# Score banks taken in two halves, weights issued ahead of the second mask, and first-batch vector work in another order

**Trace summary.** The page is one execution under the profiler, slowest core; times in us unless marked ns, Lnnn a source line. Parts: engine busy times, 40 slices in busy tenths (PEclk is TensorE's granted clock), DMA queues, the critical chain, the costliest instruction groups (busy, mean ns, idle before and its releaser), DMA issues.

```text
span 3939.9 us, 116923 instructions
## 1 busy us (share of the span) xinstructions
PE 3846.7 (98%) x51940; PEld 1792.0 (45%) x51972; DVE 3188.6 (81%) x5911; ACT 2138.2 (54%) x3304; POOL 352.5 (9%) x464
## 2 busy tenths in 40 slices
PE   5799999999999999999999999999999999999998
PEld 2344444444444444444444444444444444444444
DVE  5677889887889888889888889887889888888865
ACT  3454555555555555555555556554555555556543
POOL 0000110000010000010000010000010000010000
PEclk8999999999999999999999999999999999999999
DMA  3012211112211122211122211122211122211100
GB/s 118 16 46 61 61 39 39 49 57 61 61 38 40 48 58 61 61 34 45 46 59 61 61 34 45 46 60 61 61 34 45 45 61 61 56 39 41 33 18 23
DMA packets 220791, 194.95 MB, mean 49 GB/s; under 512 B 145328, under 2 KB 179840, under 8 KB 220032
## 3 DMA queue, kind: packets, MB, share of 16 engines
q1 hardware_dynamic: 220288, 187.48, 17.3%
HBM read 136.33 MB, written 17.54 MB: 39 GB/s over the span
## 4 chain that ended last, share of the span: by engine, by line
PE 89%; DVE 5%; DMA 2%; ACT 2%; issue 1%; POOL 1%; SPq 0%; POOLq 0%; DVEq 0%; ACTq 0%
PE M L374 39%; PE O L560 10%; PE S L408 6%; PE S L617 6%; PE O L633 6%; PE O L421 5%; PE O L575 5%; PE M L476 3%; PE O L439 3%; PE M L463 2%; PE O L651 1%; DVE PG L1175 1%; PE M L396 1%; DMA t_rows<-z 1%; DMA g<-t_rows 1%
## 5 line engine op out<-in xcount | busy, mean ns | idle before, releaser
L374 PE MATMUL M<-hT,W 128*32 128x512 f32 x6144 | 704.8, 596 | 4.1 <-ACT hT L774 1.7
L734 ACT ACTIVATE PP<-S,reach 128x1024 f32<-128x1024 f32 x504 | 543.5, 1112 | 188.8 <-PE S L408 120.9
L1037 DVE TENSOR_TENSOR PP<-PP,mT 128x1024 f32<-128x1024 f32 x504 | 594.6, 1215 | 21.8 <-ACT PP L734 21.5
L1175 DVE SCALAR_TENSOR_TENSOR PG<-g,tcg,mT 128x512 f32<-128x512 f32 x744 | 510.4, 741 | 69.1 <-DMA g<-t_rows 68.2
L374 PE MATMUL M<-W,H 128*32 128x256 f32 x8192 | 454.5, 379 | 0.0
L374 PEld LDWEIGHTS M<-hT,W 128*32 128x32 f32 x6144 | 189.1, 110 | 463.6 <-issue 376.2
L560 PE MATMUL O<-PG,V 128*32 128x512 f32 x3072 | 379.8, 601 | 0.3 <-DVE PG L1175 0.3
L374 PEld LDWEIGHTS M<-W,H 128*32 128x32 f32 x8192 | 262.5, 109 | 206.2 <-issue 33.3
L860 ACT ACTIVATE PP<-S,sh 128x1024 f32<-128x1024 f32 x252 | 271.1, 1112 | 153.6 <-PE O L633 83.2
L1293 POOL TENSOR_SCALAR ve<-mv 128x4 f32<-128x4 f32 x192 | 83.5, 435 | 3019.5 <-DVE mv L994 3005.2
L1206 DVE TENSOR_TENSOR PP<-PP,m 128x1024 f32<-128x1024 f32 x252 | 300.6, 1212 | 11.8 <-ACT PP L860 11.4
(11 more groups left out here) (155 smaller groups left out, 5190.4 us busy)
## 6 DMA issues: line engine op xcount, KB each, us to landing
g<-t_rows SPq DMA_DIRECT2D x124, 512.0 KB, 4.6
adj<-adj_in SPq DMA_DIRECT2D x32, 1024.0 KB, 5.9
x<-x_in SPq DMA_DIRECT2D x32, 512.0 KB, 4.2
out<-x SPq DMA_DIRECT2D x32, 512.0 KB, 3.4
z<-t_rows SPq DMA_DIRECT2D x62, 256.0 KB, 4.1
W<-w_in SPq DMA_DIRECT2D x1, 3200.0 KB, 14.1
mT<-z SPq DMA_TRANSPOSE x128, 2.5
m<-V SPq DMA_TRANSPOSE x128, 2.5
```

Source lines behind the costliest of these rows:

```text
L374: m = self.e.matmul(out[c:c + tile], lhsT[:, c:c + tile], rhs, start=start, stop=stop)
L734: e.activation(p[:, 2 * pair:2 * pair + 2, :], k.S[:, 2 * pair:2 * pair + 2, :], ACT.Exp, bias=k.reach[:, 7:8], scale=SC0).then_inc(k.e0.s ...
L1037: e.tensor_tensor(p[:, 2 * pair:2 * pair + 2, :], p[:, 2 * pair:2 * pair + 2, :], s.mT[:, jt:jt + 1, :].to_broadcast([128, 2, N]), ALU.mul ...
L1175: e.scalar_tensor_tensor(out=p[:, u, :], in0=s.T[hh] if b < NB - 1 else k.S[:, hh, :], scalar=s.tcg[:, 1, hh, jt:jt + 1], in1=s.mT[:, jt, ...
```

**Timings so far.**

| what | before |
|---|---|
| median of three runs | 3941.21 us (3936.66 to 3943.59) |
| profiled execution's own time | 3942.49 us |
| span of its profile | 3939.9 us |
| TensorE (PE) busy | 3846.7 us, 98% |
| VectorE (DVE) busy | 3188.6 us, 81% |
| ScalarE (ACT) busy | 2138.2 us, 54% |
| GpSimd (POOL) busy | 352.5 us, 9% |
| mean granted TensorE clock | 0.992 |

**Reference program.**

```python
# layer 0; B=32, N=512, D=256, 8 heads of 32
h = maximum(layernorm(x), 0)
n = layer_norm(h, gamma1, beta1)            # q = k = v = n, split in 8 heads
s = einsum('bhqd,bhkd->bhqk', n, n) / sqrt(32)
o = einsum('bhqk,bhkd->bhqd', softmax(where(adj > 0, s, -inf)), n)
h = h + o
x = x + h + gelu(layer_norm(h, gamma2, beta2) @ W1 + b1) @ W2 + b2
# layers 1 and 2: h = maximum(layernorm(x), 0); additive attention
#   softmax_j(leaky_relu(src_i + dst_j), masked by adj) @ (h @ W), 4 heads of 64; x = x + out
# layer 3: h = maximum(layernorm(x), 0); q, k, v projections, 4 heads of 64, masked softmax
#   (the diagonal always kept), then x = x + maximum(out @ Wo + bo, 0)
```

**Patch.**

`sc0` waits for and fills the first two score banks, and then waits for and fills the other two. The large weights are issued behind the first mask's transposes and no longer behind the second's. In the first batch `reach` moves behind the first statistics, the second mask ahead of the first mask products, and `xb` and `zb` behind the last mask product and the masks of the next batch. Many other steps of the lists swap places with a neighbour; the steady loop's lists stay as they are.

```diff
@@ Pe.sc0
         for pair in range(2):
             self.take(f"S{pair}", k.e0.at(b, 2 * c + pair))
-        for h4 in range(4):
-            h = s.hT[32 * h4:32 * h4 + 32, q, :]
-            m = e.matmul(k.S[:, h4, :], h[:, 128 * jt:128 * jt + 128], h, start=True, stop=True)
-            if h4 % 2:
-                m.then_inc(k.sc0.sem, 1)
+            for h4 in (2 * pair, 2 * pair + 1):
+                h = s.hT[32 * h4:32 * h4 + 32, q, :]
+                m = e.matmul(k.S[:, h4, :], h[:, 128 * jt:128 * jt + 128], h, start=True, stop=True)
+            m.then_inc(k.sc0.sem, 1)
@@ Sp.masks_t
-        if b == 0 and which:
+        if b == 0 and not which:
             self.load_weights()
@@ tensor_program
+    do.b2r(0, 0, 0)
     do.bd(0, 0)
-    do.b2r(0, 0, 0)
     do.prep_b(0)
@@ vector_program
-    do.reach(0)
     do.bst(0, 0, 0)
...
     do.bst(0, 1, 3)
     do.bag(0, 1, 2)
+    do.reach(0)
     do.masks(0, 0)
     do.bag(0, 1, 3)
+    do.nb(0, 1)
     do.bound(0)
-    do.nb(0, 1)
+    do.masks(0, 1)
     do.mk0(0, 0, 0)
     do.mk0(0, 0, 1)
-    do.masks(0, 1)
     do.mk0(0, 1, 0)
...
     do.mk0(0, 3, 1)
-    do.xb(0)
-    do.zb(0)
     do.mk0(0, 4, 0)
...
     do.mk0(0, 7, 1)
     do.masks(1, 0)
     do.masks(1, 1)
+    do.xb(0)
+    do.zb(0)
     do.rc(0, 0)
     do.b2r(0, 0, 0)
@@ sync_program
     do.load(1)
     do.loada(1)
+    do.load(2)
+    do.loada(2)
+    do.masks_t(1, 0)
     do.masks_t(1, 1)
-    do.load(2)
-    do.masks_t(1, 0)
-    do.loada(2)
+    do.load(3)
     do.trow(0, 1)
...
-    do.load(3)
```

More of the change, by code:

```diff
@@ L1507, in tensor_program @@
     do.grow(0, 2, 32)
+    do.w1(1, 4, 32)
     do.rows(1, 1)
-    do.w1(1, 4, 32)
     do.w1(1, 5, 32)
@@ L1520, in tensor_program @@
     do.gpv(0, 2, 1, 0)
-    do.prep_b(1)
     do.gpv(0, 2, 1, 1)
@@ L1530, in tensor_program @@
     do.gpv(0, 2, 2, 0)
+    do.prep_b(1)
     do.gpv(0, 2, 2, 1)
@@ L1534, in tensor_program @@
     do.gpv(0, 2, 3, 0)
+    do.gpv(0, 2, 3, 1)
     do.qt(2, 0)
-    do.gpv(0, 2, 3, 1)
     do.gden(0, 2, 3)
@@ L1542, in tensor_program @@
     do.b2r(0, 2, 0)
+    do.gden(1, 1, 0)
     do.b2r(0, 2, 1)
-    do.gden(1, 1, 0)
     do.gpv(1, 1, 1, 0)
@@ L1552, in tensor_program @@
     do.gden(1, 1, 2)
+    do.sc0(2, 2)
     do.gpv(1, 1, 3, 0)
-    do.sc0(2, 2)
     do.gpv(1, 1, 3, 1)
@@ L1604, in tensor_program @@
     do.pv3(0, 1, 0)
+    do.pv3(0, 1, 1)
     do.sc3(0, 3, 0)
-    do.pv3(0, 1, 1)
     do.dn3(0, 0)
@@ L1632, in tensor_program @@
     do.gpv(1, 2, 0, 1)
+    do.den3(0, 32)
     do.gden(1, 2, 0)
-    do.den3(0, 32)
     do.gpv(1, 2, 1, 0)
@@ L1654, in tensor_program @@
     do.gden(1, 2, 3)
+    do.rows3(0)
     do.gpv(2, 1, 0, 0)
+    do.b2r(1, 2, 0)
     do.bd(1, 2)
     do.sc0(3, 0)
-    do.b2r(1, 2, 0)
+    do.prep_b(2)
     do.gpv(2, 1, 0, 1)
-    do.rows3(0)
-    do.prep_b(2)
     do.gden(2, 1, 0)
@@ L1665, in tensor_program @@
     do.gpv(2, 1, 1, 0)
+    do.qt(3, 1)
     do.gpv(2, 1, 1, 1)
     do.sc0(3, 2)
-    do.qt(3, 1)
     do.gden(2, 1, 1)
@@ L1674, in tensor_program @@
     do.gpv(2, 1, 3, 0)
-    do.rows(2, 2)
     do.gpv(2, 1, 3, 1)
@@ L1684, in tensor_program @@
     do.b2r(2, 1, 1)
+    do.rows(2, 2)
     do.sc0(3, 3)
@@ L1722, in tensor_program @@
     do.pv3(1, 1, 0)
+    do.pv3(1, 1, 1)
     do.prep_b(3)
-    do.pv3(1, 1, 1)
     do.pj(2, 2, 1, 32)
@@ L1860, in tensor_program @@
     do.pv3(NB - 6, 2, 1)
+    do.w1(NB - 4, 2, 32)
     do.rows3(NB - 6)
-    do.w1(NB - 4, 2, 32)
     do.w1(NB - 4, 3, 32)
@@ L1930, in tensor_program @@
     do.qk(NB - 5, 1, 32)
+    do.sc0(NB - 3, 4)
     do.pv0(NB - 3, 2)
-    do.sc0(NB - 3, 4)
     do.qk(NB - 5, 2, 32)
@@ L1958, in tensor_program @@
     do.b2r(NB - 3, 0, 0)
-    do.b2r(NB - 3, 0, 1)
     do.sc3(NB - 5, 2, 0)
     do.sc3(NB - 5, 2, 1)
+    do.b2r(NB - 3, 0, 1)
     do.pj(NB - 4, 2, 0, 32)
@@ L2018, in tensor_program @@
     do.sc0(NB - 2, 0)
+    do.b2r(NB - 4, 2, 0)
     do.qt(NB - 2, 1)
-    do.b2r(NB - 4, 2, 0)
     do.gpv(NB - 3, 1, 0, 1)
@@ L2085, in tensor_program @@
     do.pj(NB - 3, 2, 2, 32)
+    do.sc3(NB - 4, 3, 0)
     do.pj(NB - 3, 2, 3, 32)
-    do.sc3(NB - 4, 3, 0)
     do.sc3(NB - 4, 3, 1)
@@ L2146, in tensor_program @@
     do.gpv(NB - 2, 1, 1, 1)
+    do.gden(NB - 2, 1, 1)
     do.sc0(NB - 1, 1)
-    do.gden(NB - 2, 1, 1)
     do.gpv(NB - 2, 1, 2, 0)
     do.gpv(NB - 2, 1, 2, 1)
+    do.gden(NB - 2, 1, 2)
     do.rows3(NB - 4)
-    do.gden(NB - 2, 1, 2)
     do.gpv(NB - 2, 1, 3, 0)
@@ L2200, in tensor_program @@
     do.pj(NB - 2, 2, 0, 32)
+    do.rows(NB - 2, 2)
+    do.pv3(NB - 3, 0, 1)
     do.sc3(NB - 3, 2, 1)
-    do.pv3(NB - 3, 0, 1)
     do.pv3(NB - 3, 1, 0)
-    do.rows(NB - 2, 2)
     do.pj(NB - 2, 2, 1, 32)
@@ L2226, in tensor_program @@
     do.w2(NB - 1, 0, 32)
+    do.pv3(NB - 3, 3, 1)
     do.w2(NB - 1, 1, 32)
@@ L2229, in tensor_program @@
     do.w2(NB - 1, 3, 32)
-    do.pv3(NB - 3, 3, 1)
     do.dn3(NB - 3, 1)
@@ L2265, in tensor_program @@
     do.gpv(NB - 1, 1, 2, 1)
+    do.wo(NB - 3, 1, 32)
     do.gden(NB - 1, 1, 2)
-    do.wo(NB - 3, 1, 32)
     do.gpv(NB - 1, 1, 3, 0)
@@ L2313, in tensor_program @@
     do.gpv(NB - 1, 2, 1, 0)
+    do.rows3(NB - 2)
     do.den3(NB - 2, 32)
@@ L2341, in tensor_program @@
     do.sc3(NB - 1, 1, 0)
-    do.rows3(NB - 2)
     do.sc3(NB - 1, 1, 1)
@@ L2354, in tensor_program @@
     do.pv3(NB - 1, 2, 0)
+    do.den3(NB - 1, 32)
     do.pv3(NB - 1, 2, 1)
-    do.den3(NB - 1, 32)
     do.pv3(NB - 1, 3, 0)
+    do.pv3(NB - 1, 3, 1)
     do.rd3(NB - 1)
-    do.pv3(NB - 1, 3, 1)
     do.rows3(NB - 1)
@@ L2407, in scalar_program @@
     do.w1(0, 4)
+    do.ln0(1, 1)
     do.w1(0, 5)
-    do.ln0(1, 1)
     do.w1(0, 6)
@@ L2420, in scalar_program @@
     do.lnz(0, 1, 3)
-    do.ln1(1, 3)
     do.tt(0, 1, 0)
     do.tt(0, 1, 1)
+    do.ln1(1, 3)
     do.pj(0, 1, 0)
@@ L2473, in scalar_program @@
     do.w1(1, 2)
+    do.w1(1, 3)
     do.grow(0, 2)
-    do.w1(1, 3)
     do.w1(1, 4)
@@ L2504, in scalar_program @@
     do.ex0(2, 0, 0)
+    do.ex0(2, 0, 1)
     do.gout(1, 1, 0)
-    do.ex0(2, 0, 1)
     do.ex0(2, 1, 0)
@@ L2571, in scalar_program @@
     do.w1(2, 3)
-    do.ln0(3, 0)
     do.w1(2, 4)
     do.out3(0, 1)
+    do.ln0(3, 0)
     do.ln0(3, 1)
@@ L2625, in scalar_program @@
     do.ex0(3, 4, 1)
+    do.qk(1, 2)
     do.sq3(1, 0)
-    do.qk(1, 2)
     do.ex0(3, 5, 0)
@@ L2633, in scalar_program @@
     do.ex0(3, 6, 0)
+    do.lnz(2, 2, 1)
     do.ex0(3, 6, 1)
-    do.lnz(2, 2, 1)
     do.sq3(1, 1)
@@ L2777, in scalar_program @@
     do.w1(NB - 4, 7)
+    do.ln0(NB - 3, 0)
     do.out3(NB - 6, 1)
-    do.ln0(NB - 3, 0)
     do.ln0(NB - 3, 1)
@@ L2795, in scalar_program @@
     do.pj(NB - 4, 1, 0)
+    do.gout(NB - 5, 2, 0)
     do.pj(NB - 4, 1, 1)
-    do.gout(NB - 5, 2, 0)
     do.pj(NB - 4, 1, 2)
@@ L2805, in scalar_program @@
     do.gsum(NB - 5, 2)
+    do.qt(NB - 3, 1)
     do.ex0(NB - 3, 0, 1)
-    do.qt(NB - 3, 1)
     do.gout(NB - 4, 1, 0)
@@ L2816, in scalar_program @@
     do.tt(NB - 5, 3, 0)
+    do.gsum(NB - 4, 1)
     do.tt(NB - 5, 3, 1)
-    do.gsum(NB - 4, 1)
     do.ex0(NB - 3, 2, 0)
@@ L2859, in scalar_program @@
     do.ln2(NB - 3, 2)
+    do.ln2(NB - 3, 3)
     do.pj(NB - 4, 2, 3)
-    do.ln2(NB - 3, 3)
     do.out3(NB - 5, 0)
@@ L2871, in scalar_program @@
     do.grow(NB - 4, 2)
+    do.w1(NB - 3, 3)
     do.ln0(NB - 2, 0)
-    do.w1(NB - 3, 3)
     do.ln0(NB - 2, 1)
@@ L2928, in scalar_program @@
     do.ex0(NB - 2, 5, 1)
+    do.out0(NB - 2, 0)
     do.vp(NB - 4, 0)
-    do.out0(NB - 2, 0)
     do.sq3(NB - 4, 0)
@@ L3019, in scalar_program @@
     do.ex0(NB - 1, 3, 0)
+    do.ex0(NB - 1, 3, 1)
     do.qk(NB - 3, 0)
-    do.ex0(NB - 1, 3, 1)
     do.qk(NB - 3, 1)
@@ L3027, in scalar_program @@
     do.ex0(NB - 1, 5, 1)
+    do.out0(NB - 1, 0)
     do.qk(NB - 3, 3)
-    do.out0(NB - 1, 0)
     do.sq3(NB - 3, 0)
@@ L3055, in scalar_program @@
     do.ln2(NB - 1, 0)
+    do.pj(NB - 2, 2, 3)
     do.ln2(NB - 1, 1)
     do.ln2(NB - 1, 2)
-    do.pj(NB - 2, 2, 3)
     do.ln2(NB - 1, 3)
@@ L3118, in scalar_program @@
     do.sc3(NB - 2, 1, 0)
+    do.pj(NB - 1, 2, 0)
     do.sc3(NB - 2, 1, 1)
-    do.pj(NB - 1, 2, 0)
     do.pj(NB - 1, 2, 1)
@@ L3172, in vector_program @@
     do.bag(0, 0, 0)
+    do.bst(0, 0, 3)
     do.bag(0, 0, 1)
     do.bag(0, 0, 2)
-    do.bst(0, 0, 3)
     do.bag(0, 0, 3)
@@ L3208, in vector_program @@
     do.mk0(0, 6, 0)
+    do.reach(1)
     do.pa0(0, 2, 1)
-    do.reach(1)
     do.mk0(0, 6, 1)
@@ L3259, in vector_program @@
     do.bst(0, 3, 2)
+    do.bag(0, 3, 1)
     do.bag(1, 1, 3)
-    do.bag(0, 3, 1)
+    do.w2(0, 3)
     do.nb(1, 1)
-    do.w2(0, 3)
     do.bst(0, 3, 3)
-    do.reach(2)
     do.bag(0, 3, 2)
@@ L3282, in vector_program @@
     do.gw(0, 1, 1, 1)
+    do.gw(0, 1, 2, 0)
     do.mk0(1, 0, 1)
-    do.gw(0, 1, 2, 0)
     do.gw(0, 1, 2, 1)
@@ L3289, in vector_program @@
     do.pa0(1, 0, 0)
+    do.bound(2)
     do.mk0(1, 1, 1)
@@ L3293, in vector_program @@
     do.ds(0, 1)
+    do.reach(2)
+    do.mk0(1, 2, 1)
     do.rc(0, 1)
```

(169 more changed lines are left out.)

**Effect.** The edit hardly moved the run time (-0.31%).

The changed kernel takes 3927.2 us (median of seven runs, 3922.75 to 3928.72) against 3939.81 us before (seven runs too): a ratio of 0.9969, 95% interval 0.9959 to 0.9979, or 12.6 us less. The forecast was 3928 us.

The account below looks back on a forecast made before the run. The prediction took TensorE to bound the kernel almost everywhere, leaving gains only in the fill. Its terms, 10.3 + 3 + 1.5 - 1.5 = 13.3 us, led to a forecast of 3928 us, range 3920 to 3937 us.

Parts of the forecast that it names:

- VectorE's stall on the large weights: In the fill, moving two bias additions later and issuing the weights about 12 us earlier takes about 10.3 us off.
- Statistics ahead of the bound: At the start, first statistics before the bound's part of 2 us: perhaps 1.5 us won, as that part returns before the mask.
- Score banks in halves: In the fill, TensorE waits 12.2 us for score banks; ScalarE starts one half earlier, counted as 3 us won.
- The additions on the way to the first normalisation: After the second batch's masks, the additions (2.4 us) stand on the path before the first normalisation: 1.5 us back.
- The rival, that the wait in the middle of a score step costs 0.1 us in every later step: In 248 later score steps, 25 us in all, kernel at 3952 us; chance of slower 0.05.
- The other swaps: Across the lists, the many other swaps were taken as 1 us either way.
- The lead was kept to the end: After the fill, later stages are TensorE-bound, so the lead won in the fill is kept.
- the forecast's 13.3 us: Whole change: 10.3 for the stall, 3 for halves, 1.5 for statistics, less 1.5 for the additions' new place.

**Why the prediction was right in its sum and wrong in two terms.**

**The main cause: VectorE's stall on the large weights, right.** The forecast was that two bias additions, standing in VectorE's list ahead of mask products that were ready at 42.1 us, waited 9.23 us for the weights and held up every engine until 52.45 us, and that this was worth 10.3 us. With the two additions alone moved behind the mask products, the mask product starts at 41.97 us, the first MLP at 71.79 instead of 81.92 us, and the kernel takes 3929.0 us against 3939.7 us: 10.7 of the change's 12.6 us. The forecast named the additions' move and the earlier issue of the weights as one step. They are two remedies for one wait: with the earlier issue alone the kernel took 3931.2 us, and both gains together (10.7 and 8.5 us) exceed what the whole change brings.

**Statistics ahead of the bound: right mechanism, sized too small.** Starting the first statistics ahead of the bound of the scores was put at 1.5 us, from the bound's 2 us of work. The wait in front of that work was left out: the statistics had stood behind the bound's first part, which waited until 8.60 us for its own small transfer and ended near 10.6 us, while `x` had landed by 5 us. Moved behind them alone, the bound gave the statistics 5.5 us and took 1.95 us back ahead of the mask; the MLP started 3.41 us earlier and the kernel took 3935.24 us against 3938.48 us (ratio 0.9986, 0.9977 to 0.9996).

**Score banks in halves: right that ScalarE starts earlier, wrong in the size.** The forecast counted 3 us for taking the score banks in two halves, since TensorE waited 12.2 us for them, "nearly all of it in the fill". Only 5.2 us of that lay ahead of the first MLP; 5.8 us lay between 82 and 200 us and 1.2 us behind. With the halves alone the wait fell from 12.2 to 3.0 us, and the kernel took 3937.96 us against 3938.48 us (ratio 0.9998, 0.9988 to 1.0008); with the halves taken out of the changed kernel it took 3927.67 us against 3927.2 us. Those times alone leave room for 3 us, but the traces do not. ScalarE did start one half, 1.1 us, earlier at the second step. Yet the kernel with halves led the one without by only 0.84 us at the fifth step and 0.95 us at the reciprocal, and by 0.3 us at the second batch's MLP input (174.00 against 174.29 us). The step that failed was to take the idle time ahead of score steps for time on the path. A split step begins earlier, but its second pair still waits for its banks, now inside the step (3.08 us and not 2.09 us from first to last), and its end, for which the row sums stand in line, moved by 0.1 us at the second step and 1.2 us at the third, of which the row sums took 0.64 us back.

**The additions on the way to the first normalisation: right mechanism, a little smaller.** 1.5 us was allowed for the additions' new place ahead of the first normalisation; with the additions moved alone, 0.9 us was given back (a lead of 10.88 us at the last mask products, 10.01 us at the reciprocal).

**A term that was missing: TensorE's clock.** From the reciprocal to the MLP the kernel before took 12.06 us and the changed one 13.30 us. The changed kernel's granted clock was 0.62 between 58 and 62 us, and four matmuls there took 2.04 us; in the changed kernel with its banks taken whole the clock was 1.00, the same four took 1.10 us, and the stretch 11.95 us. This 1.35 us of difference is the reason why the halves' lead of 0.95 us at the reciprocal turned into a lag of 0.4 us at the MLP. Why the clock fell in one and not in the other was not isolated, and each was one execution.

**The rival, that the wait in the middle of a score step costs 0.1 us in every later step, 25 us in all: did not come true.** With the halves alone the mean score matmul was 651 ns against 649 ns, and the time was the same within 5 us. Behind 200 us the kernel before waited for score banks for only 1.2 us in all, so there is hardly a wait to meet there.

**The other swaps: right.** The forecast took the many other swaps of neighbouring steps as 1 us either way. With the weights' issue and the first batch's order alone the kernel took 3926.37 us, the whole gain.

**The sum at the first MLP:** 3.72 us from the start, 9.94 us more by the fifth step's mask product, 0.36 us lost from there to the reciprocal, 1.24 us from there to the MLP: 12.06 us of lead, as the traces have it (81.92 to 69.86 us). The lead was kept to the end (12.6 us); TensorE is busy for 795.93 of the 800 us behind 200 us. That the forecast's 13.3 us came out so close is luck in part: the overestimate of the halves (3 us, of which under 1 us was there) covered the underestimate of the start (about 2 us).

**What to carry to other kernels.**

An engine runs its list in order, so one operation whose data come late stops everything listed behind it, ready or not: look in the fill for an idle time that ends with a transfer, and ask what behind it was ready; moving the operation and moving the transfer are then alternatives, and their gains do not add. A wait of the bounding engine is worth only what its end lets start: splitting a step can move its wait inside the step, where it reads as work, so compare when the step ends and what that starts, and not the idle time ahead of it. Where a kernel is bound by one engine all through its middle, a lead won in the fill is kept in full.

**What the runs showed that was not expected.**

- A score step of four matmuls in different row groups took 1.14 us at the full clock; at the slow pace of the first steps it took 2.09 us, and a pair of them alone took as long. With a real wait between the pairs its row read 3.08 us, all of it as busy time. So a fall of 9.2 us in TensorE's waits was not 9.2 us less of waiting.
- TensorE's busy time between 200 and 3800 us read 3586.55 us in the kernel before, 3592.19 us with only the statistics moved ahead of the bound, and 3593.37 us with the halves alone. The second of these takes its banks whole, so a difference of 6 us in this sum says nothing of the halves.
- In the changed kernel's trace the granted clock reads 1.00 between 20 and 33 us, and yet the score step at 20.02 us took 2.09 us where one at 43.61 us took 1.14 us. So here, at the start of the trace, the durations tell the pace better than the clock's row does.
- The second mask's four transposes took 12.63 us from first to last issue behind the weights' transfer, and 5.12 us ahead of it. Nothing waited for them here.
